# One adapter product moved ahead of the z stage, a transpose moved into its last pair, and two adapter products taken in plain fp32

### What does this kernel compute?

```
delta  = lora_B @ lora_A * 0.5                  # 512 x 512, rank 64
cb     = codebook / max|codebook|
scale  = exp(scale_log)                          # one per output row and group of 128 columns
norm   = (weight + delta) / scale
quant  = cb[searchsorted((cb[:-1] + cb[1:]) / 2, norm)]
w_eff  = quant * scale + delta                   # the straight-through form adds norm and takes it off again
x      = x + x @ w_eff.T
x      = x + einsum('bct,bcd->bdt', x, expert[token])
```

### What does the change do?

`lora(1)` runs directly behind `lora(0)`, before z. Six row groups instead of four are placed early (the clearing of `blocks` keeps its split of 4 and 12); of the remaining ten, ScalarE places two of the four diagonal blocks before it reads z pair 0 and two after it. `turn(0)` moves from ahead of the last z pair to its middle, between row groups 14 and 15. `lora(2)` and `lora(3)` become single fp32 matmuls on 64 rows, after products 2 and 5; the second load of the factors, the two ScalarE copies and the two VectorE subtractions go. On VectorE `add_lora(2)` moves behind `eff` of tile 1, and `make_fixed` and `low_m` move about the first steps of tiles 2 and 3; on ScalarE `normalize(2)` moves behind `high_m(1)`.

```diff
-EARLY_RT = 4
+CLEAR_RT = 4
+EARLY_RT = 6
-LORA1_AFTER = 3
-TURN0_AFTER = 6
+LATE_FIRST = 2
+LORA_AT = {2: 2, 5: 3}
...
@@ SP
-            sp.dma_start(lora_sb[R:2 * R], lora).then_inc(lora_again_in, 16)
@@ ACT
-            for q in range(PB):
+            for q in range(LATE_FIRST):
+                place_late(q)
...
                 high_z(p)
+                if p == 0:
+                    for q in range(LATE_FIRST, PB):
+                        place_late(q)
                 if p > 0:
                     low_z(p - 1)
-                if p == 4:
-                    act.wait_ge(lora_in, 16)
-                    act.wait_ge(lora_again_in, 16)
-                    nc.scalar.activation(la_hi[:], la_sb, ACT.Copy).then_inc(lora_hi_ready, 1)
-                if p == 5:
-                    nc.scalar.activation(lbt_hi_lo[:], lbt_sb, ACT.Copy).then_inc(lora_hi_ready, 1)
...
             copy_out(0)
-            normalize(2)
             copy_out(1)
             copy_out(2)
             for u in range(1, OC):
                 high_m(u)
+                if u == 1:
+                    normalize(2)
@@ PE
-                if u < 2:
-                    nc.tensor.matmul(ps[:, LORA_BANKS[u]], lbt_sb[0:R, u * P:(u + 1) * P], la_sb[0:R],
...
-                    pe.wait_ge(lora_hi_ready, 2)
-                    pe.wait_ge(lora_lo_ready, 2)
...
+                nc.tensor.matmul(ps[:, LORA_BANKS[u]], lbt_sb[:, u * P:(u + 1) * P], la_sb,
+                                 start=True, stop=True).then_inc(lora_ready, 1)
...
                 if p == 0:
                     pe.wait_ge(blocks_clear, 1)
+                    pe.wait_ge(late_blocks_clear, 1)
...
+                    if r == RT - 2:
+                        turn(0)
...
             lora(0)
+            lora(1)
...
-                if p == LORA1_AFTER:
-                    lora(1)
-                if p == TURN0_AFTER:
-                    turn(0)
             for n in range(N_OUT - 1):
                 product(n)
-                if n in (0, 2):
-                    lora(2 + n // 2)
+                if n in LORA_AT:
+                    lora(LORA_AT[n])
@@ DVE
                     dve.wait_ge(blocks_clear, 1)
+                    dve.wait_ge(late_blocks_clear, 1)
...
-            def low_and_fix(u):
-                split_lora()
-                low_m(u - 1)
-                make_fixed(u)
+            def low_and_fix():
+                low_m(0)
+                make_fixed(1)
...
-            quantize_by_chains(1, {0: lambda: low_and_fix(1), 1: lambda: low_z(PAIRS - 2), 2: add_lora_and_low_z})
-            quantize_by_chains(2, {0: lambda: fix_and_low(2), 2: lambda: add_lora(3)})
-            quantize_by_chains(3, {0: lambda: fix_and_low(3)})
+            quantize_by_chains(1, {0: low_and_fix, 1: lambda: low_z(PAIRS - 2), 2: lambda: low_z(PAIRS - 1)})
+            add_lora(2)
+            make_fixed(2)
+            low_m(1)
+            quantize_by_chains(2, {2: lambda: add_lora(3)})
+            make_fixed(3)
+            quantize_by_chains(3, {0: lambda: low_m(2)})
             low_m(3)
```

More of the change, by code:

```diff
@@ L65, in build @@
         w_sb = sb("w_sb", [P, OC, T])
[L66 to L69, removed]
+        lora_sb = sb("lora_sb", [R, T + O])
         levels_sb = sb("levels_sb", [P, OC * G + L])
@@ L134, in build @@
         lora_in = sem("lora_in")
-        lora_again_in = sem("lora_again_in")
-        lora_hi_ready = sem("lora_hi_ready")
-        lora_lo_ready = sem("lora_lo_ready")
         levels_in = sem("levels_in")
@@ L214, in _ @@
             sp.dma_start(halves[0:KINDS], experts).then_inc(experts_in, 16)
-            sp.dma_start(lora_sb[0:R], lora).then_inc(lora_in, 16)
+            sp.dma_start(lora_sb[:], lora).then_inc(lora_in, 16)
             def load_x(i):
@@ L330, in _ @@
             nc.scalar.activation(minus_ident[:], ident[:], ACT.Copy, scale=-1.0).then_inc(minus_ready, 1)
-            nc.scalar.activation(blocks[:, late], ident[:].rearrange("p (o n) -> p o n", o=1
-                                                                     ).broadcast_to([P, RT - EARLY_RT, P]),
+            nc.scalar.activation(blocks[:, CLEAR_RT:], ident[:].rearrange("p (o n) -> p o n", o=1
+                                                                          ).broadcast_to([P, RT - CLEAR_RT, P]),
                                  ACT.Copy, scale=0.0).then_inc(late_blocks_clear, 1)
@@ L340, in _, with place_late @@
                 nc.scalar.activation(own_block(q, early), turned_block(q, early), ACT.Copy).then_inc(blocks_ready, 1)
-            for q in range(PB):
+            def place_late(q):
                 nc.scalar.activation(own_block(q, late), turned_block(q, late), ACT.Copy).then_inc(late_blocks_ready, 1)
+            for q in range(LATE_FIRST):
+                place_late(q)
             def high_z(p):
@@ L426, in lora @@
                     pe.wait_ge(last_z_lo_ready, 2)
-                if u < 2:
-                    nc.tensor.matmul(ps[:, LORA_BANKS[u]], lbt_sb[0:R, u * P:(u + 1) * P], la_sb[0:R],
-                                     start=True, stop=True).then_inc(lora_ready, 1)
-                else:
-                    pe.wait_ge(lora_hi_ready, 2)
-                    pe.wait_ge(lora_lo_ready, 2)
[L433 to L436, removed]
+                nc.tensor.matmul(ps[:, LORA_BANKS[u]], lbt_sb[:, u * P:(u + 1) * P], la_sb,
+                                 start=True, stop=True).then_inc(lora_ready, 1)
             def make_z(p):
@@ L441, in make_z @@
                     pe.wait_ge(blocks_clear, 1)
+                    pe.wait_ge(late_blocks_clear, 1)
                     pe.wait_ge(blocks_ready, PB)
                 if p == EARLY_RT // 2:
-                    pe.wait_ge(late_blocks_clear, 1)
                     pe.wait_ge(late_blocks_ready, PB)
@@ L543, in _ @@
             V.memset(halves[HP:], 0.0).then_inc(unused_rows_clear, 1)
-            V.memset(blocks[:, early], 0.0).then_inc(blocks_clear, 1)
+            V.memset(blocks[:, 0:CLEAR_RT], 0.0).then_inc(blocks_clear, 1)
             dve.wait_ge(kinds_numbered, 1)
@@ L719, in _ @@
             normalize(1)
[L721 to L727, removed]
-            def low_and_fix(u):
-                split_lora()
-                low_m(u - 1)
-                make_fixed(u)
-            def fix_and_low(u):
-                make_fixed(u)
-                low_m(u - 1)
+            def low_and_fix():
+                low_m(0)
+                make_fixed(1)
             def low_z(p):
@@ L741, in low_z @@
                                 pair(z_hi, p).bitcast(F32), ALU.subtract).then_inc(last_z_lo_ready, 1)
-            def add_lora_and_low_z():
-                add_lora(2)
-                low_z(PAIRS - 1)
-            quantize_by_chains(1, {0: lambda: low_and_fix(1), 1: lambda: low_z(PAIRS - 2), 2: add_lora_and_low_z})
-            quantize_by_chains(2, {0: lambda: fix_and_low(2), 2: lambda: add_lora(3)})
-            quantize_by_chains(3, {0: lambda: fix_and_low(3)})
+            quantize_by_chains(1, {0: low_and_fix, 1: lambda: low_z(PAIRS - 2), 2: lambda: low_z(PAIRS - 1)})
[5 more added lines that the diff above has]
+            quantize_by_chains(3, {0: lambda: low_m(2)})
             low_m(3)
```

### Where does the old version spend its time?

How to read it: one execution, slowest core, us unless ns; L and a number is a source line. 1 busy time by engine, 2 the same in 40 slices (tenths; PEclk the granted TensorE clock), 3 DMA queues, 4 the chain that set the end, 5 groups by cost and what they waited for, 6 DMA issues and landing times.

```text
span 77.1 us, 1130 instructions
## 1 busy us (share of the span) xinstructions
PE 71.6 (93%) x382; PEld 59.1 (77%) x382; DVE 55.6 (72%) x155; ACT 47.3 (61%) x73; POOL 4.6 (6%) x13
## 2 busy tenths in 40 slices
PE   4995987999999999999999999999999999999950
PEld 4921976986999978888878888878888878888940
DVE  4888999999999999999899998938998020000000
ACT  1945999687499998498349994359851341320420
POOL 4500000040000004000002000020000000000000
PEclk9999999999999999999999999999999999999999
DMA  1799999999200000003510305230315033033141
GB/s 17 184 300 356 382 398 393 389 356 219 79 0 0 0 0 0 0 0 136 210 70 0 136 4 187 85 136 0 136 62 210 11 125 135 10 136 136 48 156 68
DMA packets 5606, 10.16 MB, mean 132 GB/s; under 512 B 672, under 2 KB 960, under 8 KB 5600
## 3 DMA queue, kind: packets, MB, share of 16 engines
q1 hardware_dynamic: 5408, 10.03, 37.5%
q10 hardware_dynamic: 192, 0.06, 0.4%
HBM read 5.89 MB, written 4.19 MB: 131 GB/s over the span
## 4 chain that ended last, share of the span: by engine, by line
PE 77%; ACT 16%; issue 1%; DVE 1%; ACTq 0%
PE ps L481 57%; PE ps L452 7%; ACT blocks L342 5%; ACT z_hi L346 4%; PE ps L420 4%; ACT z_lo L351 4%; PE ps L504 2%; PE ps L459 2%; PE ps L470 2%; PE ps L428 1%; ACT blocks L340 1%; DVE turned_pick L590 1%; ACT la_hi L386 1%; ACT lbt_hi_lo L388 1%; ACT m_hi L372 1%
## 5 line engine op out<-in xcount | busy, mean ns | idle before, releaser
L481 PE MATMUL ps<-z_lo,m_hi 128*128 128x512 f32 (+1 forms) x68 | 17.6, 381 | 0.1
L481 PE MATMUL ps<-z_hi,m_lo 128*128 128x512 f32 (+1 forms) x68 | 17.7, 381 | 0.0
L481 PE MATMUL ps<-z_hi,m_hi 128*128 128x512 f32 (+1 forms) x68 | 17.4, 377 | 0.0
L452 PEld LDWEIGHTS ps<-blocks,x_sb 128*128 128x128 f32 x128 | 15.1, 192 | 2.7 <-issue 2.4
L452 PE MATMUL ps<-blocks,x_sb 128*128 128x128 f32 x128 | 15.6, 276 | 0.8 <-ACT blocks L340 0.8
L377 ACT ACTIVATE x_sb<-ps 128x512 f32<-128x512 f32 x15 | 8.9, 591 | 11.7 <-PE ps L481 11.7
L481 PEld LDWEIGHTS ps<-z_lo,m_hi 128*128 128x128 f32 x68 | 12.1, 188 | 3.1 <-ACT m_hi L372 0.9
L481 PEld LDWEIGHTS ps<-z_hi,m_hi 128*128 128x128 f32 x68 | 12.4, 188 | 2.4
L481 PEld LDWEIGHTS ps<-z_hi,m_lo 128*128 128x128 f32 x68 | 12.2, 189 | 2.2
L367 ACT ACTIVATE lift<-jump,top_step 128x512 f32<-128x512 f32 x18 | 12.3, 721 | 2.0 <-DVE jump L704 1.7
L704 DVE SCALAR_TENSOR_TENSOR jump<-norm,top,lift 128x512 f32<-128x512 f32 x18 | 12.9, 755 | 0.6 <-ACT lift L367 0.3
(11 more groups left out here) (88 smaller groups left out, 60.7 us busy)
## 6 DMA issues: line engine op xcount, KB each, us to landing
x_sb<-in_x SPq DMA_DIRECT2D x8, 512.0 KB, 8.3
out<-x_sb SPq DMA_DIRECT2D x15, 256.0 KB, 2.5
w_sb<-in_weight SPq DMA_DIRECT2D x4, 256.0 KB, 8.1
lora_sb<-in_lora SPq DMA_DIRECT2D x2, 256.0 KB, 7.8
out<-x_sb SPq DMA_DIRECT2D x2, 128.0 KB, 1.9
halves<-in_experts SPq DMA_DIRECT2D x1, 64.0 KB, 2.0
levels_sb<-in_levels ACTq DMA_DIRECT2D x1, 40.0 KB, 2.0
tok_sb<-in_tokens ACTq DMA_DIRECT2D x1, 16.0 KB, 2.2
```

Of the source, the lines that this page charges most:

```text
L452: last = nc.tensor.matmul(z_bank(r)[:, g], x_sb[:, r, g * P:(g + 1) * P], blocks[:, r], start=(g == 0), stop=False, skip_group_check=True)
L481: last = nc.tensor.matmul(dst, mm[:, u, g * P:(g + 1) * P], zz[:, g, n_cols], start=(k == 0), stop=(k == 3 * G - 1))
```

### What were the times without the change?

| | |
|---|---|
| three runs | 78.97, 78.94, 78.63 us, median 78.94 us |
| profiled execution | 78.95 us, of which the span (first to last instruction on the engines) 77.1 us, so 1.85 us around it |
| busy in the span | PE 93%, PEld 77%, DVE 72%, ACT 61%, POOL 6% |
| granted TensorE clock | 1.0 in the span |

### Did it help?

The edit saved 0.55% of the run time.

The changed kernel takes 78.52 us (median of 21 runs) against 78.93 us, a ratio of 0.9945 with a 95% interval of 0.9928 to 0.9962: by the ratio 0.43 us won, where 0.6 was forecast. In a second set it was 78.60 us, ratio 0.9967 (0.9945 to 0.9988), 0.26 us won. The ratios leave out executions in which TensorE's matmuls ran at half pace for some us more at the start, with 81.8 to 81.9 us, of which the changed kernel had 5 in 33 and the kernel before none in the 50 beside them, so that the means over all 21 executions are 79.1 against 78.9 us and the gain is one of the usual execution.

A forecast was written before the change was run, and what follows sets the result against it. The chain of waits was 77% TensorE and 16% ScalarE, so TensorE's stops before the products were the target. 2.07 - 1.60 + 0.19 - 0.05 = 0.61 us won, giving 78.35 us; 8-in-10 range 77.8 to 78.8.

The forecast's parts named there:

- Start of z: TensorE's first z matmul: at 7.80 instead of 7.56 us because the blocks come later, 0.24 us lost.
- The stop at pair 0 goes: TensorE in z, waiting for `z_hi` of pair 0: the 0.76 us stop and the tail, 0.93 in all, go.
- The next to be late is `z_lo(0)` ... That costs 0.07.: z pair 3 waits for ScalarE's `z_lo(0)`: ready at 14.21 us, TensorE asks at 14.18; 0.07 us lost.
- rival 4: z not sooner: ScalarE's placements hold up pairs 2 and 3 by 0.5 us more; 78.85 us; chance 0.22 with rival 2.
- The 0.3 a stage: Argument against rival 4, in z after pair 3: each stage gives 0.3 us back (ScalarE 1.94, TensorE 2.26).
- What limits here is VectorE's `eff(0)`, by some 0.1 us.: Start of the products, forecast at 25.67 us: VectorE's `eff(0)` limits it, some 0.1 us over TensorE.
- Inline price 1.23 each: Two fp32 adapter products among the products: 1.23 us each against 0.43 split, 1.60 lost, between 0.92 and 2.18.
- Rival 1: fp32 adapter products cheap among the products: at 0.89 us each, 0.68 more won, 77.7 us; chance 0.13.
- `m_lo(0)`, `turn(1)`, `turn(2)` without a stop: TensorE's waits for VectorE at product 0 and the tile 1 and 2 transposes: 0.1 us or less to spare each.
- Rivals 2 and 3: 2: `m_lo(0)`, `turn(1)`, `turn(2)` each lack 0.15 us, 78.8 (0.22 with rival 4); 3: late `lora(3)` stops `turn(2)`, 79.5, 0.08.
- Nothing is won but that the earlier start isn't lost.: Removed split, 1.38 us off VectorE: lets `low_m(0)` end at 27.58 us, when product 0 asks at 27.6.
- The sum: Whole kernel: 2.07 won at the products' start, 1.60 lost, 0.19 won, 0.05 lost; 0.61 us won, 78.35 us.

The follow-up runs named there:

- the last run: Changed kernel with both inline adapter products on 128 rows, zeros written late, and both placed after product 2; 77.46 us, ratio 0.9816 to the kernel before.

### Why was the prediction right, and where it was off?

- *Start of z.* Forecast 7.80; 7.87 in the last run and 7.97 in the one with the transpose moved back, which have the start of before. Right within 0.1 to 0.2, though there the two adapter products (2.32 and 2.42 us) hold z up, and not the blocks.
- *The stop at pair 0 goes.* Right: 11.03 is 3.57 us after the start of z, forecast 3.64.
- *"The next to be late is `z_lo(0)` ... That costs 0.07."* This term was mis-sized: 0.97 - 0.55 = 0.42 us. I let a placement begin 0.92 us after the read ahead of it began, as a read does after a read. It begins 1.05 after it (9.52 to 10.57); `z_hi(0)` itself is read 0.07 later, and from the end of `z_lo(0)` at 14.10 to z at 14.25 it is 0.15, not 0.04. ScalarE has `z_lo(0)` ready 6.64 us after the start of z instead of 6.41, and TensorE asks when it was forecast to (6.37 and 6.38). So rival 4 came true in part: it had 0.5 us more than counted. The 0.3 a stage that was held against it didn't come back: from 14.25 to the last pair at 23.34 it is 9.09 us, and four stages of 2.26 are 9.04.
- *"What limits here is VectorE's `eff(0)`, by some 0.1 us."* Wrong as a consequence: TensorE comes to the transposes at 24.23 and finds `eff` ready but for 0.1 us, no stop. That the two are nearly equal is why the mistake of 0.35 us cost only 0.2: products 18.09 us after z, forecast 17.87. That part is luck.
- *Inline price 1.23 each.* Right: 1.26, and the weight loads show the same gaps as the earlier trace rows (0.35 and 0.76 us idle around the 64-row loads). Rival 1 is out. The Trainium skill says in "TensorEngine Tiling (Array Packing)", Tiling Modes, that changing the tiling mode drains the engine. The runs agree: with 128 rows throughout, the two gaps shrink to 0.24 us each and 0.38 us of each insert goes.
- *`m_lo(0)`, `turn(1)`, `turn(2)` without a stop.* Right: `m_lo(0)` is complete at 27.29 and asked for at 27.50, the transposes take 0.60 and 0.63. From the start of the products on, 47.47 - 46.01 = 1.46 us more, forecast 1.60 - 0.19 + 0.05 = 1.46. Rivals 2 and 3 are out. The slack was as thin as said: with 0.38 less per insert, the stops of rival 2 appeared at once, 0.2 us each.
- *"Nothing is won but that the earlier start isn't lost."* Right, and more than I saw: without that part the z part is worth nothing.
- *The sum.* Of the 2.07 us at the start 1.74 came (27.74 before, 26.00 in the last run, which starts like it), so the terms add up to 1.74 - 1.46 = 0.28 us, where the forecast had 0.61 and the two sets gave 0.43 and 0.26. The time is in the range; what the forecast had too much is the start.

### What carries over to other kernels?

Ask of each part of a change what it is worth without the others. Here an earlier start was worth 0.0 us as long as a second engine's chain kept its length, and shortening that chain by a dearer operation on the bound engine cost 1.0 us alone; together they won 0.3 to 0.4. Here an insert on the bound engine was cheapest where that engine would have waited anyway, and it was cheaper with the shape that the matmuls around it have.

### What did the runs show of the hardware?

- A matmul on 64 rows between matmuls on 128 rows cost 1.26 us, the same on 128 rows with zeros 0.88: half the rows were dearer.
- With GpSimd working on 512 columns, VectorE's fp32 operations took up to 1.49 us instead of 0.54. An idle engine was no free place for work, since the chain of the other one bound.
- TensorE's matmuls came to their full pace at different times after the same work. In the run with the fp32 products alone the first matmuls of z took 5.29 us instead of 3.81, after one adapter product at half pace; the page gives a granted clock of 1.0 for all that stretch, so only the lengths show that TensorE ran at the lower of its two levels for a part of it:

```profile
5.62 2.07 PE L423 MATMUL ps<-lora_sb 64*128 64x512 f32 x2
7.63 5.29 PE L440 MATMUL ps<-blocks,x_sb 128*128 128x128 f32 x32
```

The adapter product takes 1.12 us in the earlier trace rows. Ahead of these rows TensorE did the same in both: the warm-up and the choice of experts.
